# Local rounds: three steps of the recurrence's answers move from VectorE to GpSimd, their roots one round later, the output projection ahead of the turn-out

## Chip, cores and metric

One Trainium2 chip, and of it one core. The metric is the device time of one execution in microseconds (us). It is given as the median of several runs of the same program. The profile is one further execution, recorded by the hardware profiler. Engines are called by these names: TensorE (PE in the profile, PEld its weight loads), VectorE (DVE), ScalarE (ACT), GpSimd (POOL) and SyncE (SP, the engine that issues most DMAs here).

## What is computed

The reference is a model of two layers on x of shape 16 x 256 x 128 (16 sequences, 256 tokens, width 128). Layer 0 is a gated recurrence beside a tree-routed feed-forward part. Layer 1 has two branches that are independent until the last line: a delta-rule recurrence with 16 heads of width 8, and a stack of two layers of local attention (8 heads of width 64, window 64) with a gated feed-forward part. The change lies in the stage that computes both branches of layer 1 at once.

```
# branch 1: recurrence, then its answers are normalised per head
def step(S, inp):
    S = S * exp(gt)
    dv = (vt - einsum('bhk,bhkv->bhv', kt, S)) * bt
    S = S + einsum('bhk,bhv->bhkv', kt, dv)
    ot = einsum('bhk,bhkv->bhv', qt, S)
    return (S, ot)
_, o = scan(step, S0, xs)
o = o * rsqrt(mean(o * o, -1, keepdims=True) + 1e-05) * norm_w
# branch 2, twice: local attention and a gated feed-forward part
q, k, v = split(shift_token(x) @ wqkv)
q, k = rotary_xpos(l2norm(q) * qs, l2norm(k) * ksc)
x = x + local_attention(q, k, v) @ wo
h = layernorm(shift_token(x)) * lg + lb
a, g = split(h @ w1 + b1)
x = x + (a * gelu(g)) @ w2 + b2
# joined
x = x + s * silu(branch 2)
```

## The kernel before

The program is a row of phases. Layer 0 and the preparation of the recurrence take the first part of the span. Then comes `local_phase`, in which the change lies, and a short `finish_phase`, which reads the normalised answers from memory, gates and projects them, and stores the output.

`local_phase` works on 32 units u: 16 sequences times the 2 attention layers. Unit u + 16 is the second attention layer of sequence u. Each engine has its own loop over rounds t, and its own order of work written out by hand. In round t an engine works on unit t (projection to q, k and v), on unit t-1 (scores and probabilities) and on unit t-2 (weighing of the values, output projection, norm, feed-forward part), and a few steps belong to unit t-3. Semaphores carry every dependence. An engine that waits holds up everything behind it in its own order.

The steps that matter here, with their lines:

- TensorE: `project(t, i)` makes q, k and v for half i of the tokens (L1309, L1315). `turn_qk` transposes rotated queries and keys (L1337); its last one of a round, `turn_qk(t-1, 1, 1)`, needs the keys that GpSimd has scaled. `turn_prob` transposes probabilities (L1383). `weigh(t-2, 1)` multiplies values by probabilities (L1401). `out_proj(t-2)` is the output projection (L1411). `center` and `variance` belong to the norm (L1416, L1417, L1421). `hidden` and `contract` are the feed-forward part (L1439, L1445). `turn_out(t-3)` transposes the finished unit of the second attention layer (L1453); it is there only where t-3 is 16 or more, and before the change it stands between `weigh(t-2, 1)` and `out_proj(t-2)`.
- ScalarE: `keep_o` copies the weighed values out of PSUM (L1540). `exps` takes the exponentials of a half (L1526, eight of them with the reading of their sums). `squares` squares q and k (L1507, L1508). `square_c` (L1546), `root` (L1551, L1554), `o_roots` (L1590, L1592), `norm_roots` (L1571, L1575), `keep_pT` (L1534), then three `gelu` between two loads of function tables (L1584, L1599), and `keep_out` (L1596), the copy behind `turn_out`. The load at L1599 opens a round.
- VectorE: rotation of q and k, `maxima`, `inverse` (L1790) and `normalise` (L1797) of probabilities, `query` (L1706), the gates and the residuals. For the recurrence it also had `answer(h, 0)` (a reduction, L1714), `answer(h, 1)` (sum with a second part of the answer, L1717; square, L1719; reduction of the squares, L1722) and `o_normalise(h)` (product with the root, L1732).
- GpSimd: four steps `recur` of the recurrence in a round (eight instructions each, L1662 to L1673), and `scale_k(t, 0)` and `scale_k(t, 1)` (L1680), which scale the keys of unit t by the roots that `norm_roots(t)` makes on ScalarE.
- SyncE: `shift`, `split_v`, `store(c)` (the normalised answers of 16 steps to memory, L1280) and `load(c)` (operands of the recurrence, L1257, L1258).

GpSimd's order of a round, and the head of `recur`, before the change:

```
for t in range(U + 0):
    if on(t):
        recur(HB * t + 0)
        recur(HB * t + 1)
        scale_k(t, 0)
        recur(HB * t + 2)
        recur(HB * t + 3)
        scale_k(t, 1)
```

Of the kernel before, what the change touches and what calls it, by code (L numbers as in the profile page):

```python
# [1191 lines left out]
def local_phase(nc, m, scr):  # L1192

    U = LAYERS * B
    with Phase(nc) as ctx:
# [44 lines left out]
        S_ready, qS_read, o_ready, oss_ready, orms_ready, o_normed = (st("de_" + k) for k in ("S_ready", "qS_read", "o_ready", "oss_ready", "orms_ready", "o_normed"))  # L1240
        olog_ready, o_summed = st("de_olog_ready"), st("de_o_summed")
        turn_bank = lambda kind, k: o_ps if (kind, k) == ("qk", 2) or (kind, k) == ("prob", 3) else h_ps if (kind, k) == ("prob", 2) else ft_ps
# [7 lines left out]
        def _(sp):  # L1250
# [25 lines left out]
            def store(c):  # L1276
                sp.wait_ge(o_normed.sem, o_normed.after(2 * c + 1))
                for g in (0, 1):
                    dst = scr["o"][8 * g:8 * g + 8].rearrange("b (h v) t -> (b h) v t", v=HD)[:, :, c * CB:(c + 1) * CB]
                    sp.dma_start(dst, turned[:, c % 2, g]).then_inc(o_stored[c % 2].sem, 16)  # L1280
                if c + 2 < T // CB:
                    load(c + 2)

# [3 lines left out]
            shift(1)  # L1287
            for t in range(1, U + 3):
                if t + 1 < U:
                    shift(t + 1)  # L1290
                if t <= U:
                    split_v(t - 1)
                if t >= 3 and t % 2 and (t - 3) // 2 < T // CB:
                    store((t - 3) // 2)
            for z in (0, 1):
# [3 lines left out]
        def _(pe):  # L1299
# [156 lines left out]
            for t in range(U + 3):  # L1456
                if on(t - 2):
                    weigh(t - 2, 0)
                if on(t - 1):
                    turn_qk(t - 1, 0, 0)  # L1460
                if on(t - 3):
                    contract(t - 3)
                if on(t):
# [12 lines left out]
                if on(t - 2):  # L1476
                    weigh(t - 2, 1)
                if on(t - 3) and t - 3 >= B:
                    turn_out(t - 3)
                if on(t - 2):  # L1480
                    out_proj(t - 2)
                if on(t):
# [10 lines left out]
                if on(t - 2):  # L1493
                    hidden(t - 2, 0)
                    hidden(t - 2, 1)
                    hidden(t - 2, 2)

        @block.scalar
        def _(act):
# [98 lines left out]
            for t in range(U + 3):  # L1598
# [21 lines left out]
                if on(t - 1):  # L1620
                    exps(t - 1, 0)
                if on(t - 3) and t - 3 >= B:
                    keep_out(t - 3)
# [7 lines left out]
                if on(t - 2):  # L1631
                    root(t - 2)
                    o_roots(t - 2)
                if on(t):
# [9 lines left out]
        def _(pool):  # L1644
# [11 lines left out]
            def recur(n):  # L1656
# [17 lines left out]
                pool.wait_ge(S_ready.sem, S_ready.after(n))  # L1674

            def scale_k(u, i):
                pool.wait_ge(parts.sem, parts.after(u, i + 1))
# [4 lines left out]

            for t in range(U + 0):
                if on(t):
                    recur(HB * t + 0)
                    recur(HB * t + 1)
                    scale_k(t, 0)
# [5 lines left out]
        def _(dve):  # L1693
# [16 lines left out]
            def answer(h, part):  # L1710
                p, n0 = h // 2 % 2, HB * (h % 2)
                o = o_[:, h % 2]
                if part == 0:
                    dve.tensor_reduce(o.rearrange("p i n x -> p (i n x)"), qS[:].rearrange("p i (a k) -> p (i a) k", k=HD), AX.X, ALU.add).then_inc(o_summed.sem, 1)  # L1714
                    return
                dve.wait_ge(o_summed.sem, o_summed.after(h))
                dve.tensor_tensor(o, o, qo[:, p, 1, :, n0:n0 + HB, :], ALU.add).then_inc(o_ready.sem, 1)  # L1717
                dve.wait_ge(o_ready.sem, o_ready.after(h))
                chd.link(dve.tensor_tensor(osq[:], o, o, ALU.mult))  # L1719
                if h:  # L1720
                    dve.wait_ge(orms_ready.sem, orms_ready.after(h - 1))
                dve.tensor_reduce(oss[:], osq[:].rearrange("p i n (g v) -> p (i n g) v", v=HD), AX.X, ALU.add).then_inc(oss_ready.sem, 1)  # L1722

            def o_normalise(h):
                c = h // 2
                dve.wait_ge(orms_ready.sem, orms_ready.after(h))
                if c >= 2:
                    dve.wait_ge(o_stored[c % 2].sem, o_stored[c % 2].after(c // 2 - 1))
                at = 2 * HB * (h % 2)
                dst = turned[:, c % 2, :, :, at:at + 2 * HB].rearrange("p g v (n i) -> p i n g v", i=2)  # L1730
                r = orms[:].rearrange("p (i n g) -> p i n g", i=2, g=2).unsqueeze(4).broadcast_to([P, 2, HB, 2, HD])
                dve.tensor_tensor(dst, o_[:, h % 2].rearrange("p i n (g v) -> p i n g v", v=HD), r, ALU.mult).then_inc(o_normed.sem, 1)  # L1732

# [89 lines left out]
            for t in range(U + 2):  # L1823
# [23 lines left out]
                if on(t - 1):  # L1847
                    maxima(t - 1, 1)
                if on(t - 2):
                    gate(t - 2, 0)  # L1850
                    o_normalise(t - 2)
                    gate(t - 2, 1)
# [7 lines left out]
                if on(t - 1):  # L1860
                    answer(t - 1, 1)
                    inverse(t - 1, 1)
# [264 lines left out]
```

## Time and profile before

| what | value |
|---|---|
| median of 3 runs (lowest, highest) | 1621.24 us (1621.06, 1628.04) |
| the profiled execution: its own time | 1620.71 us |
| the profiled execution: its span | 1618.9 us |
| busy in the span: PE, DVE, ACT, POOL | 86%, 81%, 76%, 61% |
| the local phase's steady rounds begin (L1599) | from 868.16 us on, one every 23.53 us, with few exceptions |

The span is the time from the first to the last instruction in the record; the execution's own time is 1.8 us more. The shares of busy time are means over phases that have different limits, so the local phase is read from its own rounds. In a row of the timeline the first number is the start in us from the span's start, the second the duration; a bracket gives the time in which the engine stood idle before it, and whose work ended that.

### The profile page before, as it was taken

Reading aid. Unit: us, or ns where it says so; the run is one execution under the profiler, and the core shown is the slowest. Engines: PE = TensorE matmul, PEld = TensorE weight load, DVE = VectorE, ACT = ScalarE, POOL = GpSimd, SP = SyncE. Lnnn points to the kernel's source line nnn. Section 1 sums busy time; section 2 is a strip of 40 time slices with the busy share of each in tenths; the row PEclk is TensorE's granted clock in tenths of the full one; section 3 lists DMA queues with packets and bytes.
Section 4 is the critical chain, followed back from the end, with each engine's and each line's share of the span. In section 5 each row is a group of like instructions: output and inputs, shape, how many; then the busy total and the mean of one; then the engine's idle time right before and its main releaser. Section 6 shows DMA issues by size and latency. Waiting matters only on the chain. (4 is left out here: it accounts for less than half of the span.)

```text
span 1618.9 us, 31847 instructions
## 1 busy us (share of the span) xinstructions
PE 1390.4 (86%) x10504; PEld 1003.6 (62%) x10504; DVE 1306.7 (81%) x2513; ACT 1237.9 (76%) x3438; POOL 988.4 (61%) x1461
## 2 busy tenths in 40 slices
PE   5999999999999774981689999999999999999874
PEld 3677878787788672430356666666666666666652
DVE  2388797897979882766499999999999999999834
ACT  2377787888869863775288998899889999999852
POOL 0357566665657750266587877777787777778600
PEclk9999999999999887996699999999999999999987
DMA  3368667767767761898101110111111011111005
GB/s 106 106 234 290 242 226 263 258 239 247 247 224 267 272 230 28 240 256 280 55 21 42 33 42 14 39 42 42 42 33 42 15 38 43 42 42 32 18 4 156
DMA packets 147817, 206.16 MB, mean 127 GB/s; under 512 B 67779, under 2 KB 100933, under 8 KB 147525
## 3 DMA queue, kind: packets, MB, share of 16 engines
q0 software_dynamic: 36864, 134.76, 24.3%
q1 hardware_dynamic: 105554, 65.14, 15.1%
q10 hardware_dynamic: 5234, 4.23, 0.9%
q8 instruction: 84, 1.38, 0.4%
q14 instruction: 81, 0.66, 0.1%
HBM read 166.87 MB, written 24.64 MB: 118 GB/s over the span
## 5 line engine op out<-in xcount | busy, mean ns | idle before, releaser
L308 POOL DMA_INDIRECT l_rows<-in_table,l_idx x256 | 309.0, 1207 | 238.8 <-PE l_acc L455 99.6
L597 ACT ACTIVATE l_rows<-l_rows,l_act 128x128 f32<-128x128 f32 x1024 | 306.2, 387 | 2.1
L455 PE MATMUL l_acc<-l_rows,ident 128*128 128x128 f32 x2048 | 252.2, 283 | 21.5 <-ACT l_rows L597 21.4
L455 PEld LDWEIGHTS l_acc<-l_rows,ident 128*128 128x128 f32 x2048 | 245.1, 199 | 28.4 <-ACT l_rows L597 24.6
L1526 ACT ACTIVATE lo_s_ps<-lo_s_ps,lo_nmx,lo_rn 128x128 f32<-128x128 f32 x512 | 222.9, 441 | 1.7 <-DVE lo_nmx L1784 1.3
L704 DVE TENSOR_TENSOR l_rows<-l_rows,xn_tok 128x2048 f32<-128x2048 f32 x64 | 146.6, 2290 | 17.9 <-DMA l_rows<-in_table,l_idx 17.7
L705 DVE TENSOR_REDUCE l_dot<-l_rows 128x16 f32<-128x2048 f32 x64 | 146.3, 2286 | 2.2
L1662 POOL TENSOR_TENSOR lo_de_kS<-lo_de_S,lo_de_ops 128x384 f32<-128x384 f32 x128 | 128.7, 1005 | 14.5 <-DMA lo_de_ops<-scratch_ops 4.5
L421 PEld LDWEIGHTS l_S<-top_out,l_AT 128*128 128x128 f32 (+2 forms) x832 | 109.0, 196 | 29.1 <-ACT l_AT L588 16.5
L1680 POOL TENSOR_TENSOR lo_c<-lo_c,lo_rn 128x512 f32<-128x512 f32 x64 | 66.8, 1043 | 97.8 <-ACT lo_rn L1575 95.3
L421 PE MATMUL l_S<-top_out,l_AT 128*128 128x144 f32 (+3 forms) x832 | 119.1, 293 | 3.2 <-ACT l_AT L588 3.2
L397 PE MATMUL l_log<-l_xT,top_in 128*128 128x512 f32 (+1 forms) x192 | 105.9, 642 | 15.8 <-ACT l_AT L588 15.0
L588 ACT ACTIVATE l_AT<-l_log,top_bias 128x512 f32<-128x512 f32 (+1 forms) x96 | 63.1, 676 | 73.0 <-PE l_log L413 71.8
L1526 ACT ACTIVATION_READ_ACCUMULATOR lo_s_ps<-lo_s_ps,lo_nmx,lo_rn 128x1 f32 x512 | 109.9, 215 | 0.0
L1668 POOL TENSOR_TENSOR lo_de_outer<-lo_de_dv,lo_de_ops 128x256 f32<-128x256 f32 x128 | 80.3, 627 | 10.0
L1782 DVE TENSOR_REDUCE lo_nmx<-lo_s_ps 128x4 f32<-128x512 f32 x128 | 81.8, 680 | 4.8 <-PE lo_s_ps L1362 4.8
L1309 PE MATMUL lo_q_ps<-wqkv,lo_hT 128*128 128x512 f32 x128 | 68.7, 619 | 15.2 <-DVE lo_c L1774 11.5
L1797 DVE TENSOR_TENSOR lo_prob<-lo_s_ps,lo_rsum 128x1024 f32<-128x1024 f32 x64 | 78.4, 1225 | 2.6 <-DVE lo_rsum L1790 0.5
L1739 DVE TENSOR_REDUCE lo_ss<-lo_sq 128x16 f32<-128x1024 f32 x64 | 77.4, 1209 | 3.9 <-ACT lo_sq L1508 3.9
L1411 PE MATMUL lo_h_ps<-lo_oT,wo 128*128 128x256 f32 x256 | 65.6, 400 | 15.8 <-ACT lo_oT L1540 15.8
L1337 PE MATMUL lo_ft_ps<-ident,lo_c 128*128 128x128 f32 x384 | 60.3, 280 | 19.2 <-DVE lo_gg L1814 12.6
L1337 PEld LDWEIGHTS lo_ft_ps<-ident,lo_c 128*128 128x128 f32 x384 | 42.9, 143 | 52.9 <-issue 52.9
(267 smaller groups left out, 3555.4 us busy)
## 6 DMA issues: line engine op xcount, KB each, us to landing
lo_VE<-lo_V SPq DMA_DIRECT2D x64, 128.0 KB, 3.1
scratch_ops<-pr_ops SPq DMA_DIRECT2D x4, 1792.0 KB, 7.3
lo_de_ops<-scratch_ops SPq DMA_DIRECT2D x16, 448.0 KB, 4.3
l_rows<-in_table,l_idx POOLq DMA_INDIRECT x256, 6.1
lo_de_qo<-scratch_qo SPq DMA_DIRECT2D x16, 256.0 KB, 5.1
x_tok<-in_x SPq DMA_DIRECT2D x8, 256.0 KB, 5.2
scratch_q<-pr_stage_q SPq DMA_DIRECT2D x8, 256.0 KB, 3.7
scratch_k<-pr_stage_k SPq DMA_DIRECT2D x8, 256.0 KB, 4.7
```

What stands on the lines that cost most here:

```text
L308: pool.indirect_dma_start(rows[L][:, r % SLOTS, p, :], None, a[f"table{L}"], bass.IndirectOffsetOnAxis(ap=at[:, p:p + 1], axis=0)).then_in ...
L397: ins = pe.matmul(log_ps[n % 2][0:width_of(k), :], w["top_in"][:, at_of(k):at_of(k) + width_of(k)], xT[:, h % 3, :], start=True, stop=(d = ...
L421: mm = lambda out, q, j, c0, c1, start: pe.matmul(out, at(q, j), w["top_out"][0:width_of(q), q, c0:c1], start=start, stop=True, skip_group ...
L455: ins = pe.matmul(out, m["ident"][:], rows[L][:, r % SLOTS, p, (FAN + f) * D:(FAN + f + 1) * D], start=False, stop=(L == 5 and k == PICK - ...
L597: ins = act.activation(z, z, ACT.Copy, scale=actv[L][:, r % 2, k:k + 1])
L704: ch.link(dve.tensor_tensor(prod, prod, x, ALU.mult))
L705: ch.link(dve.tensor_reduce(four(dot[L][:]), prod, AX.X, ALU.add))
L1337: ins = pe.transpose(out, c1[:, i, at], m["ident"][:])
L1526: ins = act.activation(here, here, ACT.Exp, scale=rn[:, v % 2, j, 2 * k + e:2 * k + e + 1], bias=nmx[:, j, e, k:k + 1], accum_out=sums[:, ...
L1662: link(pool.tensor_tensor(kS[:], both, by_key(n, U0, 3), ALU.mult))
L1668: link(pool.tensor_tensor(outer[:], dv[:].rearrange("p (i g v) -> p i g v", g=2, v=HD).unsqueeze(4).broadcast_to([P, 2, 2, HD, HD]), by_ke ...
L1782: ins = dve.tensor_reduce(nmx[:, j, e, :], s_ps[:, e, :].rearrange("p (k t) -> p k t", t=P), AX.X, ALU.max, negate=True)
```

## The change

VectorE keeps the two reductions of the answers. GpSimd gets the sum, the square (`finish_o`) and the product with the root (`o_normalise`), placed between `recur(4t)` and `recur(4t+1)`. The reduction of the squares, `answer(h, 1)`, moves on VectorE from the end of round h+1 to round h+2, ahead of the gates. ScalarE takes the roots `o_roots` of a group one round later, behind `exps(t-1, 0)`, where they stood behind `root(t-2)`. On SyncE `load` is issued on its own in odd rounds, and `store` one round later, in even rounds. On TensorE `out_proj(t-2)` is put ahead of `turn_out(t-3)`; the three steps `weigh(·, 0)`, `turn_qk(·, 0, 0)` and `contract` are written at the end of a round where they stood at the head of the next one.

```diff
@@ SyncE
-                if c + 2 < T // CB:
-                    load(c + 2)
...
-            for t in range(1, U + 3):
+            for t in range(1, U + 4):
...
-                if t >= 3 and t % 2 and (t - 3) // 2 < T // CB:
-                    store((t - 3) // 2)
+                if t >= 3 and t % 2 and (t - 3) // 2 + 2 < T // CB:
+                    load((t - 3) // 2 + 2)
+                if t >= 4 and t % 2 == 0 and (t - 4) // 2 < T // CB:
+                    store((t - 4) // 2)
@@ TensorE
             for t in range(U + 3):
-                if on(t - 2):
-                    weigh(t - 2, 0)
-                if on(t - 1):
-                    turn_qk(t - 1, 0, 0)
-                if on(t - 3):
-                    contract(t - 3)
                 if on(t):
                     project(t, 0)
...
                 if on(t - 2):
                     weigh(t - 2, 1)
+                    out_proj(t - 2)
                 if on(t - 3) and t - 3 >= B:
                     turn_out(t - 3)
-                if on(t - 2):
-                    out_proj(t - 2)
                 if on(t):
                     project(t, 1)
...
                     hidden(t - 2, 2)
+                if on(t - 1):
+                    weigh(t - 1, 0)
+                if on(t):
+                    turn_qk(t, 0, 0)
+                if on(t - 2):
+                    contract(t - 2)
@@ ScalarE
                 if on(t - 1):
                     exps(t - 1, 0)
+                if on(t - 3):
+                    o_roots(t - 3)
                 if on(t - 3) and t - 3 >= B:
                     keep_out(t - 3)
...
                     root(t - 2)
-                    o_roots(t - 2)
@@ GpSimd
+            def finish_o(h):
+                p, n0 = h // 2 % 2, HB * (h % 2)
+                o = o_[:, h % 2]
+                pool.wait_ge(o_summed.sem, o_summed.after(h))
+                pool.tensor_tensor(o, o, qo[:, p, 1, :, n0:n0 + HB, :], ALU.add).then_inc(o_ready.sem, 1)
+                pool.wait_ge(o_ready.sem, o_ready.after(h))
+                if h:
+                    pool.wait_ge(oss_ready.sem, oss_ready.after(h - 1))
+                pool.tensor_tensor(osq[:], o, o, ALU.mult).then_inc(o_squared.sem, 1)
+
+            def o_normalise(h):
+                c = h // 2
+                pool.wait_ge(orms_ready.sem, orms_ready.after(h))
+                if c >= 2:
+                    pool.wait_ge(o_stored[c % 2].sem, o_stored[c % 2].after(c // 2 - 1))
+                at = 2 * HB * (h % 2)
+                dst = turned[:, c % 2, :, :, at:at + 2 * HB].rearrange("p g v (n i) -> p i n g v", i=2)
+                r = orms[:].rearrange("p (i n g) -> p i n g", i=2, g=2).unsqueeze(4).broadcast_to([P, 2, HB, 2, HD])
+                pool.tensor_tensor(dst, o_[:, h % 2].rearrange("p i n (g v) -> p i n g v", v=HD), r, ALU.mult).then_inc(o_normed.sem, 1)
...
-            for t in range(U + 0):
+            for t in range(U + 3):
                 if on(t):
                     recur(HB * t + 0)
+                if on(t - 3):
+                    o_normalise(t - 3)
+                if on(t - 2):
+                    finish_o(t - 2)
+                if on(t):
                     recur(HB * t + 1)
@@ VectorE
                 if part == 0:
+                    if h >= 2:
+                        dve.wait_ge(o_normed.sem, o_normed.after(h - 2))
                     dve.tensor_reduce(...)
                     return
-                dve.wait_ge(o_summed.sem, o_summed.after(h))
-                dve.tensor_tensor(o, o, qo[:, p, 1, :, n0:n0 + HB, :], ALU.add).then_inc(o_ready.sem, 1)
-                dve.wait_ge(o_ready.sem, o_ready.after(h))
-                chd.link(dve.tensor_tensor(osq[:], o, o, ALU.mult))
+                dve.wait_ge(o_squared.sem, o_squared.after(h))
...
                 if on(t - 2):
+                    answer(t - 2, 1)
                     gate(t - 2, 0)
-                    o_normalise(t - 2)
                     gate(t - 2, 1)
...
-                    answer(t - 1, 1)
                     inverse(t - 1, 1)
                     normalise(t - 1, 1)
```

## Rows read from the trace of the kernel before

**Rows 1.** Windows of two whole rounds: length, busy us per engine (instructions), PEclk, DMA.

```profile
868.16:891.69 23.53, 21.66 (x202) 15.15 (x200) 22.59 (x44) 21.33 (x60) 17.96 (x35) 1.00 0.31 72
1221.66:1245.19 23.53, 22.02 (x204) 15.34 (x202) 22.59 (x44) 21.59 (x61) 17.96 (x35) 1.00 0.01 2
```

**Rows 2.** Timeline, one round of the second attention layer, all engines.

```profile
1226.68 0.20 DVE L1790 RECIPROCAL lo_rsum<-lo_sums 128x8 f32<-128x8 f32 x1 [0.39 <-ACT lo_s_ps L1526]
...
1230.44 0.66 PE L1383 MATMUL lo_o_ps<-ident,lo_prob 128*128 128x128 f32 x4
...
1231.77 0.34 PE L1401 MATMUL lo_o_ps<-lo_pT,lo_VE 128*64 128x64 f32 x4 [0.24 <-ACT lo_pT L1534]
...
1233.00 0.58 ACT L1540 COPY lo_oT<-lo_o_ps 128x512 f32<-128x512 f32 x1 [0.80 <-PE lo_o_ps L1401]
...
1233.64 1.99 PE L1411 MATMUL lo_h_ps<-lo_oT,wo 128*128 128x256 f32 x8 [0.31 <-ACT lo_oT L1540]
...
1239.11 0.38 ACT L1546 ACTIVATE lo_sqx<-lo_h_ps 128x256 f32<-128x256 f32 x1 [0.15 <-PE lo_h_ps L1417]
...
1241.39 0.66 PE L1383 MATMUL lo_ft_ps<-ident,lo_prob 128*128 128x128 f32 x4
...
1242.08 0.58 ACT L1534 COPY lo_pT<-lo_ft_ps 128x512 f32<-128x512 f32 x1
```

**Rows 3.** Groups of instructions by line, VectorE: count, busy us, mean ns.

```profile
L1719 DVE TENSOR_TENSOR lo_de_osq<-lo_de_o 128x128 f32<-128x128 f32 x32 | 15.7, 490 | 1.1
...
L1717 DVE TENSOR_TENSOR lo_de_o<-lo_de_o,lo_de_qo 128x128 f32<-128x128 f32 x32 | 12.7, 396 | 0.0
...
L1732 DVE TENSOR_TENSOR lo_de_turned<-lo_de_o,lo_de_orms 128x128 f32<-128x128 f32 x31 | 11.4, 368 | 0.0
```

**Rows 4.** Timeline of ScalarE, same round: behind the exponentials, then the roots.

```profile
1236.97 0.41 ACT L1596 COPY xn_tok<-lo_ft_ps 128x256 f32<-128x256 f32 x1
...
1241.11 0.29 ACT L1590 ACTIVATE lo_de_olog<-lo_de_oss,cols 128x16 f32<-128x16 f32 x1
1241.43 0.22 ACT L1592 ACTIVATE lo_de_orms<-lo_de_olog 128x16 f32<-128x16 f32 x1
...
1241.80 0.23 ACT L1575 ACTIVATE lo_rn<-lo_ss_log 128x32 f32<-128x32 f32 x1
```

**Rows 5.** Groups of instructions by line, GpSimd: count, busy us, mean ns.

```profile
L1668 POOL TENSOR_TENSOR lo_de_outer<-lo_de_dv,lo_de_ops 128x256 f32<-128x256 f32 x128 | 80.3, 627 | 10.0
...
L1670 POOL TENSOR_TENSOR lo_de_part<-lo_de_outer 128x128 f32<-128x128 f32 x128 | 58.2, 455 | 10.0
...
L1056 POOL TENSOR_TENSOR pr_ops<-pr_Yv,pr_be 128x512 f32<-128x512 f32 x8 | 10.3, 1282 | 40.2 <-DVE pr_aq L1109 39.7
```

**Rows 6.** Timeline of GpSimd: one key scaling, one whole step, the wait.

```profile
1228.69 1.04 POOL L1680 TENSOR_TENSOR lo_c<-lo_c,lo_rn 128x512 f32<-128x512 f32 x1
1229.82 1.00 POOL L1662 TENSOR_TENSOR lo_de_kS<-lo_de_S,lo_de_ops 128x384 f32<-128x384 f32 x1
...
1234.23 1.00 POOL L1662 TENSOR_TENSOR lo_de_kS<-lo_de_S,lo_de_ops 128x384 f32<-128x384 f32 x1
...
1242.20 1.04 POOL L1680 TENSOR_TENSOR lo_c<-lo_c,lo_rn 128x512 f32<-128x512 f32 x1 [2.99 <-ACT lo_rn L1575]
```

**Rows 7.** Timeline of TensorE: the last turning of keys, and the turn-out.

```profile
1230.93 0.60 PE L1337 MATMUL lo_ft_ps<-ident,lo_c 128*128 128x128 f32 x4
...
1232.90 0.44 PE L1453 MATMUL lo_ft_ps<-ident,lo_y 128*128 128x128 f32 x2
```

**Rows 8.** Timeline of the local phase's last instructions on SyncE and ScalarE.

```profile
1574.78 1.28 SPq L1280 DMA_DIRECT2D scratch_o<-lo_de_turned  x2
...
1575.67 1.28 ACT L1599 ACT_TABLE_LOAD   x1
...
1578.84 0.37 ACT L1596 COPY xn_tok<-lo_ft_ps 128x256 f32<-128x256 f32 x1 [1.89 <-PE lo_ft_ps L1453]
```

**Rows 9.** The stores of L1280 by line: their landing.

```profile
DMA to landing us min/median/max: 2.5/2.6/4.1
```

More of the change, by code:

```diff
@@ L1240, in local_phase @@
         S_ready, qS_read, o_ready, oss_ready, orms_ready, o_normed = (st("de_" + k) for k in ("S_ready", "qS_read", "o_ready", "oss_ready", "orms_ready", "o_normed"))
-        olog_ready, o_summed = st("de_olog_ready"), st("de_o_summed")
+        olog_ready, o_summed, o_squared = st("de_olog_ready"), st("de_o_summed"), st("de_o_squared")
         turn_bank = lambda kind, k: o_ps if (kind, k) == ("qk", 2) or (kind, k) == ("prob", 3) else h_ps if (kind, k) == ("prob", 2) else ft_ps
@@ L1722, in answer @@
                 dve.tensor_reduce(oss[:], osq[:].rearrange("p i n (g v) -> p (i n g) v", v=HD), AX.X, ALU.add).then_inc(oss_ready.sem, 1)
[L1724 to L1732, printed above, removed]
             def sums_of(u, i):
```

## The prediction

> **What bounds the kernel now.** I read the table of windows first, because the mean busy shares mix phases. A round of the local phase lasts 23.53 us in either attention layer, and VectorE is busy for 22.59 of it, TensorE for about 22, ScalarE for 21.5, GpSimd for 17.96 [rows 1]. Three engines are nearly full, so a busy share can't say which one sets the round. The timeline can: in one round I followed back from each start to what it waited for [rows 2]. The reader is to see that the starts form a closed chain that changes engine at each wait. I call the start of ScalarE's copy `keep_o` of a second half, at 1233.00, the zero K. TensorE's `out_proj` starts at K+0.64, as that copy ends. Then TensorE runs through `project(t,1)` and `center`; `square_c` waits 0.15 for it and starts at K+6.11. TensorE goes on to its last `turn_prob` (1241.39+0.66 = 1242.05), `keep_pT` starts at 1242.08, and ScalarE is full to the end of the next exponentials. VectorE waits 0.39 for them before `inverse` [rows 2], normalises, TensorE turns and `weigh` follows, and the next `keep_o` starts at K+23.53. I call this **loop A**. VectorE is in it for `inverse` and `normalise` alone, right behind a wait. GpSimd is not in it: it waits 2.99 a round for `rn`, that is `norm_roots` [rows 6].
>
> **What leaves VectorE.** Sum, square and product are 0.396 + 0.490 + 0.368 = 1.25 us a round [rows 3]. Sum and square stand directly before `inverse`, which already waits 0.39 on ScalarE [rows 2]; without them it waits longer. The product stands between gates. `gate(t-2,0)` waits for the first `gelu`; the moved reduction of squares stands there now, and `gate(t-2,2)` comes at most 0.2 earlier. TensorE then does what leads to `turn_prob`, which waits for `normalise`, so this buys nothing. **Worth: 0.**
>
> **The roots on ScalarE.** They take 0.32 + 0.22 = 0.54 at most, between `root` and `norm_roots` [rows 4]. Leaving that place gains nothing: `keep_pT`, behind them, starts 0.03 after TensorE's `turn_prob` ends [rows 2]. In their new place they delay `squares(t,1)`, and with it ScalarE on its way to `square_c`. ScalarE was free 0.15 before `square_c`, at 1238.96 [rows 2]. In the first layer there is no `keep_out`, which takes 0.41 [rows 4], and the round is as long [rows 1]; 0.54 - 0.41 = 0.13 fits into the 0.15: 0. In the second layer both stand there, and ScalarE would be free at 1239.50, while TensorE's own delay (next part) brings `square_c` to 1239.11 + 0.25 = 1239.36. So 0 to 0.14 a round comes on top, the lower end if the next instruction starts before a root has ended. I take 0.05, nearer to that end, because 0.54 counts both roots to their last moment: **13 x 0.05 = 0.7**.
>
> **The PE order.** Writing `weigh(·,0)`, `turn_qk(·,0,0)` and `contract` at the end of a round instead of at the next one's head leaves TensorE's sequence as it was, first and last rounds included: 0. What moves is `turn_out`. It ran at 1232.90 [rows 7], in the gap in which TensorE waited for `keep_o`: `out_proj` still waited 0.31 behind it [rows 2]. Now the gap stays empty, `out_proj` starts at the same K+0.64, and two transposes stand before `project(t,1)`. Four take 0.49 (1230.44 to 1230.93) [rows 2, 7], so two cost 0.25, straight in loop A, down to `square_c`, which waits for TensorE. Rounds with `turn_out` and `project` both are t = 19 to 31: **13 x 0.25 = 3.3**. Bounds: 0, if something else hides it, and 0.44, the recorded length of the pair: 5.7. I take 0.25, since pipelined transposes are priced by their spacing.
>
> **What GpSimd gains in work, and its new wait.** `o_normalise(t-3)` now waits for `o_roots(t-3)`, which ScalarE does behind `exps(t-1,0)`. Behind it on GpSimd are `finish_o`, `recur(4t+1)` and both key scalings; `turn_qk(t,1,1)`, with `weigh` right behind it, waits for the second. So a **loop B** closes through the same K. Its steps:
>
> - `keep_o` and the exponentials end at 1236.97: K+3.97 [rows 2, 4]. Roots: 0.32 + 0.22 [rows 4]: K+4.51.
> - ScalarE to GpSimd: 1241.80 + 0.23 to 1242.20, 0.17 [rows 4, 6]: K+4.68.
> - Three instructions of 128 elements. No row shows them there. The nearest has 128 elements at 0.455; one with scattered writes of the same step takes 1.282 for 512 elements against 1.04 for 512 contiguous [rows 5, 6], a fourth of which adds 0.06 for the product. From start to start, scaling to step is 1.13 for 1.04, a gap of 0.09 [rows 6]. So 0.51 + 0.46 + 0.46 + 0.27 = 1.70. Bounds: 1.37 without gaps, and 2.15 if each takes the 0.627 of the row with 256 elements. I take 1.70: K+6.38.
> - `recur` 4.41, scaling 1.13, two `recur` 8.82, scaling 1.04 [rows 6]: K+21.78. The roots of the keys are there by K+9.03 (1241.80 + 0.23) [rows 4], so `scale_k(t,0)` no longer waits for them. GpSimd's 2.99 of idle time is what covers the work.
> - To TensorE as from ScalarE (1233.00 + 0.58 to 1233.64, 0.06) or as above 0.17: `turn_qk(t,1,1)` starts at K+21.84 to 21.95; it was at 1230.93 + 23.53, K+21.46 [rows 7]. Its four transposes take 0.49, so `weigh` comes at K+22.33 to 22.44, where it was at 1231.77 + 23.53, K+22.30 [rows 2].
>
> So loop B is 23.56 to 23.67, a tie with loop A's 23.53. In the second layer loop A is 23.53 + 0.25 + 0.05 = 23.83 and hides it. In the first, t = 4 to 18: **15 x 0.07 = 1.0**, with bounds of 0 (1.37 above) and 15 x 0.6 = 9 (2.15).
>
> A rule speaks against this move. The Trainium skill, "GPSIMD Engine Reference", section "Engine selection", holds that two-input elementwise work is about twice as fast on VectorE as on GpSimd. The 128 elements cost 0.455 on GpSimd and 0.37 to 0.49 on VectorE [rows 3, 5], so at this size the trace shows no such factor; by the rule the sum would be that of the doubled-price rival below.
>
> **SyncE and the end.** `load` now waits for GpSimd's sum (K+5.8 or so by the steps above) and no longer for a store; GpSimd reads its operands from K+21.9 on. `store` waits for the product, K+5.2, of the next round. `shift` and `split_v`, queued behind either, bring data that TensorE reads in the round after the next: 0. The last store is different. It was issued at 1574.78; now its roots come after the table load, 1575.67 + 1.28 = 1576.95 [rows 8], then 0.54 + 0.17 + 0.51 [rows 4, 6] and 0.05: 1578.2. Its second DMA goes 0.64 later and lands 2.6 after that [rows 8, 9]: 1581.4. The phase ended with `keep_out` at 1578.84 + 0.37 = 1579.21 [rows 8]. **+2.2** (0 to 3.7, with the slowest landing of [rows 9]).
>
> **Sum.** 3.3 + 0.7 + 1.0 + 2.2 = 7.2 on the profiled execution's 1620.71 gives 1627.9. The median lies 0.5 above that execution, so 1628.4, 0.4% slower. Half a per cent, 8.1 us, is about what a measurement of this kernel can tell from no change.
>
> **Rivals.**
>
> 1. GpSimd becomes the bound (slower). If its three instructions or the hand-over to TensorE cost 0.4 more than I have, loop B is 24.0 and decides in both layers: 15 x 0.47 + 13 x 0.47 + 2.2 = 15.4: 1636.6. The loop decides from 23.53 (first layer) and 23.83 (second) on. For it: my margin is under 0.1, and a step that waits shifts all 17 us of work behind it. Against: while GpSimd waits, VectorE's `query` runs, so it may be less disturbed than before.
> 2. Doubled price (slower). Each of the three takes twice its VectorE row, 2.51 against 1.43: loop B is 24.7, 28 x 1.15 + 2.2 = 34.4: 1655.6. For it only the page; against it [rows 3, 5].
> 3. VectorE sets the round after all (faster). It is the busiest [rows 1]. Then 31 x 1.25 = 38.8 less 2.2 would come off: 1584.6. Against: its 0.39 of waiting right behind the removed work.
> 4. The turn-out is hidden and loop B stays under A, so the change does nothing in the rounds: only the end's 2.2 is left, 1623.4.
>
> **How the numbers follow.** Forecast 0.50 (1624 to 1631), rival 1 0.27, rival 2 0.04, rival 3 0.07, rival 4 0.12. Faster by over 0.5%: rival 3, 0.07. Slower by over 0.5% (above 1629.3): rivals 1 and 2 and the forecast's own upper edge, 0.36. Within: 0.57. The range leaves out rivals 2 and 3 and the far tail of 1: 1621 to 1639. The first attention layer's price is the widest bound in it.
>
> **What would show it.** In the profile after: POOL's wait for `rn` gone and one for `orms` in its place of about 1.5 to 2 us a round; VectorE's wait before `inverse` grown to over 1 us; rounds of 23.5 to 23.7 in the first layer and of 23.8 in the second; `out_proj` waiting longer than 0.31 in the second layer, with `turn_out` behind it; the last store some 3.4 us later. Rounds shorter than 23.4 in either layer, or longer than 24, would make the forecast wrong.

## The result and the profile after

The changed kernel takes 1628.12 us, the median of 20 runs, against 1621.91 of 20 runs of the kernel before. The ratio is 1.0049, with an interval from 1.0034 to 1.0063. The whole interval lies above 1: the change is slower, by 5.5 to 10.2 us. Single times of one kernel lie several us apart. The phases ahead of the local one, the same code in all twelve profiles of this case, end between 772.78 and 784.35 us (by the first table load of the local phase), while most rounds of the local phase repeat to 0.02 us. So the experiments are read by the length of a round, which a function table load of ScalarE opens.

The first fence is the page of the kernel after, busy time by engine. The second is the table of windows, ten whole rounds of each attention layer, with the columns of [rows 1].

```profile
PE 1384.2 (85%) x10504; PEld 999.6 (62%) x10504; DVE 1267.6 (78%) x2417; ACT 1236.6 (76%) x3438; POOL 1013.2 (63%) x1557
```

```profile
908.50:1144.24 235.74, 216.71 (x1966) 151.34 (x1964) 210.43 (x391) 212.47 (x600) 187.50 (x371) 1.00 0.15 36
1262.90:1503.45 240.55, 219.42 (x1984) 154.12 (x1982) 216.49 (x392) 216.26 (x610) 185.24 (x371) 1.00 0.15 35
```

Where [rows 1] had 23.53 us in both layers, a round is now 23.54 in the first (one longer round in the window makes the mean 23.57) and 24.02 in the second (the window holds one of 24.38). VectorE is busy 21.0 to 21.6 us of a round instead of 22.59, and no round is shorter for it. The table of waits of the local phase (us in total, times, longest) says where that time went:

```profile
POOL lo_de_turned L1694 <- issue: 71.4, 26, 8.7
DVE lo_rsum L1804 <- ACT lo_s_ps L1525: 70.9, 63, 2.3
...
POOL lo_de_turned L1694 <- ACT lo_de_orms L1591: 40.3, 6, 18.2
```

VectorE waits for the exponentials (second line, 1.1 a time over both halves of each round; in [rows 2] one half waited, 0.39); GpSimd waits for the roots of the answers instead of those of the keys. "issue" in the first line is a wait for which the view shows no releaser; its place is the same.

The second layer's 0.49 us a round is the main loss. Here is the timeline of one such round, first of the kernel before (the instructions that [rows 2] leaves out; its zero K, the start of `keep_o`, is 1233.00), then of the kernel after (K = 1346.66).

```profile
1234.33 2.31 DVE L1706 TENSOR_TENSOR lo_de_qS<-lo_de_S,lo_de_qo 128x512 f32<-128x512 f32 x2
...
1235.47 1.02 PE L1309 MATMUL lo_q_ps<-wqkv,lo_hT 128*128 128x512 f32 x2
...
1237.88 0.59 ACT L1508 ACTIVATE lo_sq<-lo_k_ps 128x512 f32<-128x512 f32 x1
...
1238.60 1.21 DVE L1739 TENSOR_REDUCE lo_ss<-lo_sq 128x16 f32<-128x1024 f32 x1
...
1239.84 0.18 DVE L1747 TENSOR_SCALAR lo_ss_floored<-lo_ss 128x32 f32<-128x32 f32 x1
1239.93 0.42 DVE L1760 TENSOR_TENSOR lo_c<-lo_q_ps,tab 128x256 f32<-128x256 f32 x1
...
1241.26 0.47 DVE L1807 SCALAR_TENSOR_TENSOR lo_hn<-lo_h_ps,cols,lo_rstd 128x256 f32<-128x256 f32 x1
...
1241.88 1.04 PE L1439 MATMUL lo_h_ps<-lo_hn,w 128*128 128x256 f32 x4
...
1244.71 0.46 ACT L1584 ACTIVATE lo_gg<-lo_ft_ps,b_local 85x256 f32<-85x256 f32 x1
```

```profile
1346.66 0.59 ACT L1539 COPY lo_oT<-lo_o_ps 128x512 f32<-128x512 f32 x1 [0.80 <-PE lo_o_ps L1401]
...
1347.30 1.99 PE L1411 MATMUL lo_h_ps<-lo_oT,wo 128*128 128x256 f32 x8 [0.68 <-ACT lo_oT L1539]
...
1347.99 1.57 DVE L1731 TENSOR_TENSOR lo_de_qS<-lo_de_S,lo_de_qo 128x512 f32<-128x512 f32 x2
...
1349.13 0.38 PE L1453 MATMUL lo_ft_ps<-ident,lo_y 128*128 128x128 f32 x2
...
1349.35 1.02 PE L1309 MATMUL lo_q_ps<-wqkv,lo_hT 128*128 128x512 f32 x2
...
1350.64 0.34 ACT L1589 ACTIVATE lo_de_olog<-lo_de_oss,cols 128x16 f32<-128x16 f32 x1
1350.88 0.20 DVE L1804 RECIPROCAL lo_rsum<-lo_sums 128x8 f32<-128x8 f32 x1 [0.86 <-ACT lo_s_ps L1525]
...
1351.01 0.22 ACT L1591 ACTIVATE lo_de_orms<-lo_de_olog 128x16 f32<-128x16 f32 x1
...
1351.13 0.35 ACT L1595 COPY xn_tok<-lo_ft_ps 128x256 f32<-128x256 f32 x1
...
1351.87 0.60 ACT L1507 ACTIVATE lo_sq<-lo_k_ps 128x512 f32<-128x512 f32 x1
...
1352.50 1.22 DVE L1753 TENSOR_REDUCE lo_ss<-lo_sq 128x16 f32<-128x1024 f32 x1 [0.16 <-ACT lo_sq L1507]
...
1353.69 0.45 POOL L1664 TENSOR_TENSOR lo_de_kS<-lo_de_kS 128x128 f32<-128x128 f32 x1
1353.76 0.43 DVE L1761 TENSOR_SCALAR lo_ss_floored<-lo_ss 128x32 f32<-128x32 f32 x1
...
1354.10 0.41 DVE L1774 TENSOR_TENSOR lo_c<-lo_q_ps,tab 128x256 f32<-128x256 f32 x1
...
1355.43 0.47 DVE L1821 SCALAR_TENSOR_TENSOR lo_hn<-lo_h_ps,cols,lo_rstd 128x256 f32<-128x256 f32 x1
...
1355.95 1.13 PE L1439 MATMUL lo_h_ps<-lo_hn,w 128*128 128x256 f32 x4
...
1358.32 0.85 DVE L1798 TENSOR_TENSOR lo_nmx<-lo_nmx,lo_rn 128x8 f32<-128x8 f32 x1
...
1358.85 0.47 ACT L1583 ACTIVATE lo_gg<-lo_ft_ps,b_local 85x256 f32<-85x256 f32 x1
```

Four of VectorE's steps are needed here (lines of the kernel after): `sums` adds up the squares of q and k (L1753), `floors` bounds the sums from below (L1761), `cross` is a part of the rotation (L1774, L1775) and `normed` the product of the norm (L1821).

Counted from K, two delays start in this round. TensorE's `project` comes 0.22 later (K+2.69 for K+2.47), because `turn_out` now stands ahead of it. And ScalarE's second `squares` ends 0.34 later (K+5.81 for K+5.47), because the two roots stand ahead of it. VectorE's `sums` waits for that (0.16) and starts 0.24 later. `floors`, behind it, takes 0.43 where it took 0.18. From there on all is about half a microsecond late: `cross` (K+7.44 for K+6.93) and `normed` (K+8.77 for K+8.26) by 0.51, `hidden` by 0.41, the third `gelu` by 0.48. The table load that opens the next round comes K+12.68 where it came K+12.19.

In the first layer nothing is lost. Next is GpSimd's timeline there (with TensorE's instruction behind it), the end of one round and the head of the next (K = 1061.42).

```profile
1058.20 1.04 POOL L1700 TENSOR_TENSOR lo_c<-lo_c,lo_rn 128x512 f32<-128x512 f32 x1
...
1059.35 0.61 PE L1337 MATMUL lo_ft_ps<-ident,lo_c 128*128 128x128 f32 x4
...
1066.11 0.42 POOL L1694 TENSOR_TENSOR lo_de_turned<-lo_de_o,lo_de_orms 128x128 f32<-128x128 f32 x1 [2.14 <-issue]
1066.47 0.45 POOL L1680 TENSOR_TENSOR lo_de_o<-lo_de_o,lo_de_qo 128x128 f32<-128x128 f32 x1
1067.01 0.40 POOL L1684 TENSOR_TENSOR lo_de_osq<-lo_de_o 128x128 f32<-128x128 f32 x1
1067.37 1.00 POOL L1662 TENSOR_TENSOR lo_de_kS<-lo_de_S,lo_de_ops 128x384 f32<-128x384 f32 x1
```

The three new instructions take 1.26 from first start to the step behind them. TensorE turns the scaled keys 0.11 after the scaling (1058.20 + 1.04), at K-2.07, which is where it did so before.

Last, the timeline at the end of the local phase, to be held against [rows 8]:

```profile
1575.41 1.28 ACT L1598 ACT_TABLE_LOAD   x1
...
1577.77 1.24 SPq L1280 DMA_DIRECT2D scratch_o<-lo_de_turned  x2
...
1578.58 0.37 ACT L1595 COPY xn_tok<-lo_ft_ps 128x256 f32<-128x256 f32 x1 [1.32 <-PE lo_ft_ps L1453]
...
1585.40 2.09 ACTq L1932 DMA_DIRECT2D fi_x<-scratch_x  x4
```

And the next phase's first transfer in the kernel before:

```profile
1583.35 2.83 ACTq L1919 DMA_DIRECT2D fi_x<-scratch_x  x4
```

The last store is issued 2.36 after the table load; in the kernel before it was issued 0.89 ahead of it [rows 8]. The next phase's first transfer follows the load by 9.99; in the kernel before it was 7.68 (1583.35 less 1575.67). That is 2.31 more.

From the first table load of the phase to the last, 34 rounds take 802.63 us (772.78 to 1575.41) where they took 796.81 (778.86 to 1575.67). With the end that is 5.82 + 2.31 = 8.1 us. The ratio says 0.0049 x 1621.91 = 7.9; the two medians lie 6.2 apart. The two profiled executions themselves differ by 1.7 us only (1622.44 after, 1620.71 before), mostly because the phases ahead were 6.1 us shorter in the one after (772.78 and 778.86 at the first table load).

### The profile page after: what moved, and what is told of

It is laid out like the page before. It is cut to its first block and busy times, and to the rows that moved or that the text cites. A ratio compares the mean times of both kernels' runs of the same rounds, so it can differ in the third digit from the quotient of the medians.

```text
span 1620.6 us, 31883 instructions
## 1 busy us (share of the span) xinstructions
PE 1384.2 (85%) x10504; PEld 999.6 (62%) x10504; DVE 1267.6 (78%) x2417; ACT 1236.6 (76%) x3438; POOL 1013.2 (63%) x1557
## 3 DMA queue, kind: packets, MB, share of 16 engines
q0 software_dynamic: 36864, 134.76, 24.5%
## 5 line engine op out<-in xcount | busy, mean ns | idle before, releaser
L455 PEld LDWEIGHTS l_acc<-l_rows,ident 128*128 128x128 f32 x2048 | 241.8, 196 | 28.3 <-ACT l_rows L597 24.4
L1411 PE MATMUL lo_h_ps<-lo_oT,wo 128*128 128x256 f32 x256 | 65.6, 400 | 21.6 <-ACT lo_oT L1539 21.6
L1694 POOL TENSOR_TENSOR lo_de_turned<-lo_de_o,lo_de_orms 128x128 f32<-128x128 f32 x32 | 13.3, 417 | 111.7 <-issue 71.4
L1753 DVE TENSOR_REDUCE lo_ss<-lo_sq 128x16 f32<-128x1024 f32 x64 | 77.5, 1210 | 5.9 <-ACT lo_sq L1507 5.9
```

Source lines behind the costliest of these rows:

```text
L455: ins = pe.matmul(out, m["ident"][:], rows[L][:, r % SLOTS, p, (FAN + f) * D:(FAN + f + 1) * D], start=False, stop=(L == 5 and k == PICK - ...
```

## The experiments

Each is an edit of the kernel after, or adds to the one named. Lengths are those of most rounds; "end" is from the last table load to the next phase's first transfer.

| kernel | first layer | second layer | end | time |
|---|---|---|---|---|
| before | 23.53 | 23.53 | 7.68 | median 1621.91 |
| after | 23.54 | 24.02 | 9.99 | median 1628.12 |
| turn-out back | 23.54 | 24.02 | 9.99 | one run 1629.14 |
| roots in the gap | 23.54 and 23.63 | 23.76 | 10.00 | one run 1625.88 |
| both | 23.52 to 23.60 | 23.53 to 23.61 | 9.98 | one run 1618.38 |
| finish later | 23.54 | 23.83 | 9.99 | one run 1630.11 |
| norm early | 23.74 | 23.76 | 10.00 | one run 1631.09 |
| roots late | 24.61 | 24.82 | 12.14 | one run 1663.69 |
| project first | 23.51 | 23.56 | 10.00 | one run 1614.25 |
| project first, norm early | 23.14 | 23.19 | 10.00 | one run 1604.60 |
| the same, end early | 23.14 | 23.19 | 7.78 | one run 1608.73, then a median of 1606.47 |

**Which of the two delays is paid.** The first run puts the turn-out back ahead of the output projection. The second moves the roots on ScalarE to where it waits for TensorE ahead of `keep_o`. The third does both.

```
-                    out_proj(t - 2)
                 if on(t - 3) and t - 3 >= B:
                     turn_out(t - 3)
+                if on(t - 2):
+                    out_proj(t - 2)
```

> The changed kernel with turn_out ahead of out_proj again, as before the change; all else as changed. The measure is the length of a round. Theory (two causes): the second layer's 24.02 us has 0.22 us from turn_out in front of project, and the rest comes over VectorE: the roots make ScalarE's squares late, VectorE's sum of squares waits for them, the norm's product and hidden come late, and the third gelu waits. Then taking turn_out back alone leaves 23.8 to 24.0 in the second layer and 23.54 in the first. Rival (turn_out alone): all of the 0.49 is turn_out's time on TensorE, and the second layer goes back to 23.53.

```
                     keep_k(t - 1, 1)
+                if on(t - 3):
+                    o_roots(t - 3)
                 if on(t - 2):
                     keep_o(t - 2, 1)
                 if on(t - 1):
                     exps(t - 1, 0)
-                if on(t - 3):
-                    o_roots(t - 3)
```

> The changed kernel with o_roots(t-3) put where ScalarE waits 0.80 us for weigh, between keep_k(t-1,1) and keep_o(t-2,1); turn_out stays behind out_proj. Theory (two causes): squares are late only by turn_out's 0.22, the sum of squares hardly waits, and second-layer rounds are 23.75; the first layer 23.53. GpSimd's wait for the roots goes. Rival (turn_out alone): second-layer rounds stay at 24.02.

> Both edits: turn_out ahead of out_proj, and the roots in ScalarE's gap of 0.80 us. Both theories: 23.53 in both layers, as before the change; what is left of the change is the later last store, +2.3 us between the last round's start and the next phase. If some third cost exists (GpSimd's extra work holding up VectorE, say) rounds stay above 23.6.

The windows of ten rounds of the second layer, with the turn-out back, then with the roots in the gap, then with both (each holds one longer round, of 24.37, 24.11 and 23.88):

```profile
1269.61:1510.19 240.58, 220.89 (x1984) 154.39 (x1982) 216.38 (x392) 214.98 (x611) 188.75 (x371) 1.00 0.15 35
```

```profile
1268.12:1506.06 237.94, 218.67 (x1986) 153.07 (x1984) 210.15 (x391) 216.25 (x610) 192.11 (x371) 1.00 0.16 36
```

```profile
1265.62:1501.57 235.95, 220.60 (x1985) 153.43 (x1983) 215.95 (x391) 216.29 (x611) 191.37 (x371) 1.00 0.16 36
```

Undoing the turn-out alone gains nothing: 24.02 is left, just above the 23.8 to 24.0 expected, and the rival's 23.53 is refuted. Moving the roots alone takes off 0.26 and leaves 23.76, which is the turn-out's 0.22 over 23.54. Both together give 23.56, near the round of before. So the two delays run side by side to the gelus, and the round pays the longer one, 0.49 by way of the roots.

A small miss of the second run is its first layer, where every other round is 0.09 longer. In its timeline `floors` takes 0.28 to 0.30 in those rounds and 0.18 in the others, which the next paragraphs explain:

```profile
884.71 0.28 DVE L1761 TENSOR_SCALAR lo_ss_floored<-lo_ss 128x32 f32<-128x32 f32 x1
...
908.35 0.18 DVE L1761 TENSOR_SCALAR lo_ss_floored<-lo_ss 128x32 f32<-128x32 f32 x1
```

**What is in the 0.49.** `sums` is only 0.24 late; the rest is the long `floors`. In the second layer's timeline of the kernel after, shown above, GpSimd's L1664 starts 0.07 ahead of `floors` and ends at 1354.14, 0.05 ahead of its end. To test whether VectorE is held by it, this run shifts what GpSimd does at that moment:

```
-                if on(t - 2):
-                    finish_o(t - 2)
                 if on(t):
                     recur(HB * t + 1)
                     scale_k(t, 0)
+                if on(t - 2):
+                    finish_o(t - 2)
+                if on(t):
                     recur(HB * t + 2)
```

> The kernel after, with the sum and square of the answers (finish_o) behind the first scaling of keys on GpSimd instead of ahead of the second step. Theory: in the second layer VectorE's floors of the key sums takes 0.43 us instead of 0.18 because it is held until the GpSimd instruction that runs beside it ends, and half of the extra 0.49 us a round comes from that. With the edit the steps of the recurrence come about 0.9 us earlier, and the instruction of GpSimd that runs when floors starts (1353.76 in the profile after) is the one of 0.24 us that would end at about 1353.95; floors then takes about 0.24 us, and the second layer's round is 23.80 to 23.87 us instead of 24.02. The first layer stays at 23.54, since the last scaling of keys comes no later. Rival: floors is long for a reason of its own (its operands come late); then it stays at 0.43 us and the round at 24.02 us.

Its timeline in the second layer, and its window of ten rounds there:

```profile
1361.76 0.24 POOL L1666 TENSOR_TENSOR lo_de_pred<-lo_de_kS 128x32 f32<-128x32 f32 x1
...
1361.80 0.24 DVE L1762 TENSOR_SCALAR lo_ss_floored<-lo_ss 128x32 f32<-128x32 f32 x1
```

```profile
1271.52:1510.13 238.61, 219.62 (x1984) 153.32 (x1982) 208.85 (x391) 215.73 (x610) 188.48 (x371) 1.00 0.15 35
```

With a GpSimd instruction of 0.24 beside it `floors` takes 0.24, and the round is 23.83, shorter by the 0.19 that it gained. So 0.25 of the 0.49 is VectorE held by GpSimd (0.19 of it taken away here, 0.06 still there), and the 0.24 that is left is the late squares. In the same round GpSimd holds the product behind the maxima too (L1798 above: 0.85, and 0.17 in this run). That is not on the path: the product ends at 1359.17, behind the start of the third gelu, and from the table load to the next `keep_o` the kernel after takes 11.34 (24.02 less 12.68), as the kernel before does (23.53 less 12.19).

**The path through the norm.** If `normed`, late on VectorE, is what hands the delay on, doing it ahead of half of `cross` must take it away:

```
-                    cross(t, 1)
+                    cross(t, 1, 0)
                 if on(t - 2):
                     normed(t - 2)
                 if on(t):
+                    cross(t, 1, 1)
```

> The changed kernel with VectorE's norm product normed(t-2) between the two halves of cross(t,1) instead of behind both; turn_out and the roots as changed. Theory (the second layer's 0.49 us runs over late squares, VectorE's sum of squares, floors, cross, normed, then hidden and the third gelu): the product comes some 0.3 earlier, hidden is then held by TensorE's own 0.22 of turn_out, and second-layer rounds are 23.75 to 23.85; first layer 23.54. Rival (the rest is lost elsewhere, in the maxima or the gates, which GpSimd holds up): 24.02 stays.

The second layer falls to 23.75 or 23.76, as expected, and 24.02 is refuted. The first layer was a miss: it rises to 23.74. There VectorE now waits 0.56 for the root of the variance, its later work comes later, and the product behind the maxima (L1798) is held by GpSimd in turn, as this timeline shows (the first ends at 1063.11, the second at 1063.13). The gates behind it come 1.07 later against the table load than in the kernel after, TensorE waits 1.34 for them where it waited 0.26, and behind the projection ScalarE's first `squares` start 0.24 later.

```profile
1062.11 1.00 POOL L1662 TENSOR_TENSOR lo_de_kS<-lo_de_S,lo_de_ops 128x384 f32<-128x384 f32 x1
1062.46 0.67 DVE L1798 TENSOR_TENSOR lo_nmx<-lo_nmx,lo_rn 128x8 f32<-128x8 f32 x1
```

The hold is 0.41 longer than in the kernel after (0.67 for 0.26); that it alone makes the 0.2 was not tried.

**Is loop B there?** The roots behind `squares(t, 1)` start everything on GpSimd later:

```
                     exps(t - 1, 0)
-                if on(t - 3):
-                    o_roots(t - 3)
                 if on(t - 3) and t - 3 >= B:
                     keep_out(t - 3)
                 if on(t):
                     squares(t, 1)
+                if on(t - 3):
+                    o_roots(t - 3)
+                if on(t):
                     keep_v(t, 1)
```

> The changed kernel with o_roots(t-3) behind squares(t,1), some 1 us later than in the changed kernel; turn_out behind out_proj. Theory that GpSimd's chain (roots, three steps, three recurrence steps, two key scalings, last turning of keys, weigh) closes a loop: in the changed kernel the last turning starts 0.11 us after the key scaling ends, and 0.24 us of slack is left before weigh, so the first layer's rounds go to 23.54 - 0.24 + 0.97 = 24.3, and the second layer's to 24.5 to 24.8. Rival (the chain has room): first layer 23.5, second 23.75, as in the run with the roots in the gap.

The timeline of one round of the first layer (K = 1056.90 at its start) shows the product and TensorE's wait for the second scaling of the keys:

```profile
1062.95 0.42 POOL L1695 TENSOR_TENSOR lo_de_turned<-lo_de_o,lo_de_orms 128x128 f32<-128x128 f32 x1 [2.71 <-issue]
...
1078.59 1.04 POOL L1701 TENSOR_TENSOR lo_c<-lo_c,lo_rn 128x512 f32<-128x512 f32 x1
...
1079.69 0.66 PE L1337 MATMUL lo_ft_ps<-ident,lo_c 128*128 128x128 f32 x4 [0.97 <-POOL lo_c L1701]
```

Now loop B decides. The product starts at K+6.05 instead of K+4.69 (1066.11 - 1061.42), 1.36 later, and the round is 1.07 longer, more than the theory gave it in the first layer (24.3 expected) and just above it in the second (24.5 to 24.8). So in the kernel after loop B lies 0.29 under loop A, at about 23.25, an estimate that takes the way behind the product as equally long in both: no cost, and little room.

**Versions that are shorter.** With both orders undone, the first of these runs does the queries and keys of `project(t, 1)` ahead of `turn_out` and `out_proj`, and the values behind it. In the same edit the queries wait only until VectorE has read the last ones, no longer for the keys too, so the gain of this run is that of the order and of this looser wait together. The second adds the early norm. The third adds an early end: the last group's reduction ahead of the last `normed`, and its roots behind the last `root`.

```
                     weigh(t - 2, 1)
+                if on(t):
+                    project(t, 1)
...
                     out_proj(t - 2)
                 if on(t):
-                    project(t, 1)
+                    values(t, 1)
```

> Both repairs (roots in ScalarE's gap, turn_out ahead of out_proj) and, on TensorE, the queries and keys of project(t,1) ahead of out_proj, in the 0.67 us in which it waits for keep_o; the values behind out_proj. Theory (loop A: TensorE from keep_o to the last turn_prob sets the round): center comes 0.67 earlier, but the norm product on VectorE soon sets hidden, so rounds are 23.3 to 23.45 in the first layer and 23.4 to 23.6 in the second. Rival (VectorE or ScalarE is already the bound): 23.53 or more.

> The run before with normed(t-2) between the halves of cross(t,1). Theory: the norm product is what held the run before, so another 0.1 to 0.3 goes: 23.1 to 23.3 in the first layer, 23.3 to 23.5 in the second. Rival (something else holds it): as the run before.

> The run before with the last group's sum of squares ahead of the last norm product and its roots behind root(31), ahead of the load of the gelu table, so that the last store does not wait for the next table. Rounds as the run before; from the start of ScalarE's last round to the first issue of the next phase 7.7 us as before the change, where the changed kernel has 10.0. Rival (the last store is not what ends the phase): 10.0 stays.

```
-                if on(t - 3):
+                if on(t - 3) and t < U + 2:
                     o_roots(t - 3)
...
                     root(t - 2)
+                if t == U + 1:
+                    o_roots(t - 2)
```

The first alone missed what was expected of the first layer (23.51). With the norm early, 23.14 and 23.19 come out, 0.39 and 0.34 under the kernel before; in the second layer that is less than the 23.3 to 23.5 expected. The early end brings the end from 10.00 to 7.78, near the 7.68 of before, which shows that the late store was the cause of the 2.3 us. That kernel was timed:

> The kernel of e8_end_early once more, timed. Theory: its gain is in the length of the local rounds (23.14 and 23.19 us each against 23.53 before, 32 full rounds, some 12 us) and the end of the local phase is as before, so the ratio to the kernel before is 1 - 12/1621 = 0.993, with the spread of single times (some 5 us) around it. Rival: the preparation ahead of the local rounds takes the gain back, because its length is not the same with another order of the first round's work; then the ratio is 0.997 to 1.001 while the rounds still read 23.14 and 23.19 us.

It takes 1606.47 us, the median of 6 runs, against 1621.27 of 11 runs of the kernel before: a ratio of 0.9918, with an interval from 0.9886 to 0.995. The rounds read 23.15 and 23.19, and the 34 rounds take 782.37 us (779.73 to 1562.10) against 796.81. The theory's 0.993 lies inside the interval, the rival's 0.997 outside. It beats both kernels. Whether its orders shorten the kernel before as well, where VectorE still has the three steps, was not tried: no run here says how much of this gain the change itself made room for.

## Why the prediction was right, and where it was not

The time came out within 0.3 us of the forecast, 1628.4. The ratio of 1.0049 lies inside the half per cent that counted as no change, its interval reaches to 1.0063. That interval is 4.7 us wide, so an agreement within 0.3 is partly luck. By the prediction's own sign the forecast even fails, narrowly: rounds longer than 24 were to make it wrong, and the second layer's are 24.02. Not every step behind it held.

- **Loop A, and VectorE worth 0: right.** VectorE lost 1.55 us of busy time a round in the first layer (22.59 [rows 1] to 21.04), and the round went from 23.53 to 23.54. Its waits before `inverse` are 1.1 us on average, as forecast over 1; the half that [rows 2] shows has 1.70 in most rounds of the first layer and 1.10 in the second.
- **The turn-out, 13 x 0.25: the size was right, its place in the sum was not.** `project` comes 0.22 later and `out_proj` waits 0.68 for 0.31 [rows 2]. With the roots out of the way this costs 0.22 a round. In the kernel after it costs nothing, since a longer delay runs beside it.
- **The roots, 13 x 0.05: the step that failed.** It said that what the roots take from ScalarE "comes on top" at `square_c`, by 0 to 0.14. It followed ScalarE to its own next meeting with TensorE and did not ask who else reads what stands behind the roots. VectorE's `sums` does, 0.13 after the squares ended (1237.88 + 0.59 to 1238.60), and behind `sums` stand `floors`, `cross` and `normed`. The delay went through them to `hidden` and the third gelu: 0.24, and 0.25 more as VectorE met GpSimd. So a round pays 0.49 where the forecast had 0.30 for both terms, and 13 x 0.49 = 6.4 us stand where it had 4.0.
- **Loop B, 15 x 0.07: too dear.** The product starts at K+4.69, forecast K+4.68. But the three instructions take 1.26, not 1.70: they last 0.40 to 0.45 each, not 0.455 and a scatter's price more, and one that waits for nothing starts ahead of the end of the one in front of it (1066.11 + 0.42 against 1066.47). So TensorE turns the keys at K+21.47 (23.54 - 2.07), not K+21.84 or later. The term is 15 x 0.01.
- **The end: right.** 2.3 for 2.2.
- **The sum.** 6.4 + 0.15 + 2.3 = 8.8 by most rounds, and 8.1 by the marks, against a forecast of 7.2. Most of the difference between 8.8 and 8.1 is one round at the phase's start, 21.49 after and 22.16 before. The failed step was 2.4 too low and the first layer's term 0.85 too high, so part of the agreement is two errors that offset each other.

Of the rivals, GpSimd as the bound was real but not reached: its loop is 0.29 under the other. The doubled price would have needed 2.51 for the three; they take 1.26. The Trainium skill, "GPSIMD Engine Reference", section "Engine selection", has GpSimd at about half of VectorE's speed on two inputs; the trace disagrees at 128 elements, 0.40 to 0.45 us each against 0.37 to 0.49 [rows 3]. VectorE as the bound fell with its waits. The change with no effect in the rounds fits the first layer alone.

## What to carry to other kernels

When a step is moved on an engine, follow each reader of whatever it now stands ahead of, not only the engine's own next wait. Delays that run side by side to one meeting are priced by the longest, not added, and undoing one part of a change can therefore show nothing. An engine relieved behind a wait gains only waiting: 1.25 us of VectorE work less shortened no round, while another order on the loop that closes, here of the projection and the norm, took off 0.34 to 0.39. That was measured with this work already gone from VectorE, so it doesn't show that the order alone would do it.

## What the hardware showed beside this

Two of VectorE's short instructions, `floors` and the product behind the maxima, both with all operands in SBUF, are held until the GpSimd instruction then running has ended. `floors` takes 0.18 with GpSimd idle, 0.43 beside one of 0.45 and 0.24 beside one of 0.24; the product takes 0.17 alone and 0.67 beside one of 1.00. Where held they ended 0.01 to 0.05 after the GpSimd instruction; one that had started before GpSimd's was not held. Not every such instruction is: `inverse`, with its one input and its output in SBUF, takes 0.20 alone (above) and 0.20 beside a GpSimd instruction that has 0.87 to run, in the run with the roots late:

```profile
1049.57 1.00 POOL L1663 TENSOR_TENSOR lo_de_kS<-lo_de_S,lo_de_ops 128x384 f32<-128x384 f32 x1
1049.70 0.20 DVE L1805 RECIPROCAL lo_rsum<-lo_sums 128x8 f32<-128x8 f32 x1 [1.62 <-ACT lo_s_ps L1525]
```

The other way round, `query` on VectorE took 2.31 with GpSimd at work beside it and takes 1.57 where GpSimd waits for most of that time. The Trainium skill, "GPSIMD Engine Reference", section "Specifications", says that the two engines share their SBUF interfaces and contend where VectorE reads two SBUF inputs or runs in a two-port mode. The product behind the maxima, with two SBUF inputs, agrees; `floors`, with one, is held as well, `inverse`, with one, is not, and no run here shows in which mode either ran.
